# y kept in PSUM, its high part between two halves of the exponentials, the squares' product behind the next scores, output sums one step later, gate first at unit changes

## What was changed

- y stays in `p_intra`: VectorE multiplies by the gate in place there, and the copies that make the high part, the low part and the squares read it from that bank. The next scores therefore wait for the squares to have been taken.
- ScalarE takes the high part of y after four of the eight exponentials; before, it stood after all eight and the gate's SiLU. The squares stay behind the SiLU.
- The squares' product moves from the place behind the output product to the place behind the scores of the same step. It writes into `p_flip`, the bank of the transposed x, so it also waits until ScalarE has copied the transposed x of the next step out of that bank. VectorE reads the sums at the start of a later step.
- The output sums and the inverse root for them come one step later.
- At a unit change TensorE projects the gate first, ScalarE takes its SiLU before the squares, and GpSimd makes the decayed scores before the skip part (c = 0 and c = 4); in the other steps GpSimd's skip part comes behind the two scaled copies of x.

The diff, with unchanged lines cut:

```diff
--- before.py
+++ after.py
@@ -1432,7 +1432,6 @@
         ecum = n.sb("exp_cum", [P, UT, P])
-        y = n.sb("y", [P, UT, P])
         ysq = n.sb("y_squares", [P, UT, P])
@@ -1576,6 +1575,7 @@
                     wait(pe, flip_out, step(g, k))
+                    wait(pe, ms_read, step(g, k) - (1 if c % CPS == 0 else 2))
                     for j in range(UT):
@@ -1589,12 +1589,13 @@
-                def square_sums(g, k, dst):
+                def square_sums(g, k, flips):
...
                     pe.wait_ge(sq_sum, s * 2 + 2)
+                    pe.wait_ge(flip_out, flips)
                     wait(pe, ms_read, s)
-                    pe.matmul(dst[:, 0:1], ysq[:, 0], one[:], start=True, stop=True).then_inc(ms_mm, 1)
+                    pe.matmul(p_flip[:, 0:1], ysq[:, 0], one[:], start=True, stop=True).then_inc(ms_mm, 1)
@@ -1634,8 +1635,7 @@
                         if c == 0:
-                            if first and k == 0:
-                                project_gate(-3)
+                            project_gate(-3 if first and k == 0 else s)
                             conv_event(*convs[0])
@@ -1644,10 +1644,9 @@
                                 project_out(*before)
-                                square_sums(*before, p_inter)
                             else:
                                 project_gate(-1)
-                            project_gate(s)
+                                project_gate(s)
                         else:
@@ -1656,7 +1655,6 @@
                                 wait(pe, skip_sum, n_carries(g, k))
-                                wait(pe, ms_read, s - 1)
                                 for j in range(UT):
@@ -1666,8 +1664,6 @@
                                 project_out(*before)
-                                pe.wait_ge(skip_sum, n_carries(g, k + 1))
-                                square_sums(*before, p_inter)
@@ -1682,7 +1678,7 @@
                         pe.wait_ge(xdt_done, s + 1)
-                        wait(pe, y_done, s)
+                        wait(pe, sq_done, s)
                         for h in range(UNIT_HEADS):
@@ -1690,17 +1686,16 @@
                             project_out(*before)
-                            pe.wait_ge(skip_sum, n_carries(g, k + 1))
-                            square_sums(*before, p_inter)
+                        if before:
+                            square_sums(*before, s + 2 if (k + 1) % CPS else s + 1)
...
                 groups(pe, group)
-                pe.wait_ge(ms_read, GROUPS * STEPS - 1)
+                pe.wait_ge(skip_sum, n_carries(GROUPS, 0))
                 experts.flip(pe, 0)
...
                 project_out(GROUPS - 1, STEPS - 1)
-                pe.wait_ge(flip_out, GROUPS * STEPS)
-                square_sums(GROUPS - 1, STEPS - 1, p_flip)
+                square_sums(GROUPS - 1, STEPS - 1, GROUPS * STEPS)
                 pe.wait_ge(ms_read, GROUPS * STEPS)
@@ -1736,12 +1731,13 @@
                     wait(act, out_done, s)
-                    act.activation(yT[:, 0], y[:], ACT.Copy).then_inc(y_high, 1)
+                    act.activation(yT[:, 0].rearrange("p j t -> p (j t)"), p_intra, ACT.Copy).then_inc(y_high, 1)
...
                 def square_y(g, k):
...
+                    act.wait_ge(y_split, step(g, k) + 1)
                     wait(act, ms_mm, step(g, k))
-                    act.activation(ysq[:], y[:], ACT.Square).then_inc(sq_done, 1)
+                    act.activation(ysq[:].rearrange("p j t -> p (j t)"), p_intra, ACT.Square).then_inc(sq_done, 1)
@@ -1754,14 +1750,15 @@
-                def decay_exps(s, k):
+                def decay_exps(s, k, lo=0, hi=UNIT_HEADS):
...
                     act.wait_ge(arg_done, s + 1)
-                    for h in range(UNIT_HEADS):
+                    for h in range(lo, hi):
                         head = half * UNIT_HEADS + h
                         m = act.activation(decay[:, k % 2, h], decay[:, k % 2, h], ACT.Exp, bias=neg[:, c, head:head + 1])
-                    m.then_inc(exp_done, 1)
+                    if hi == UNIT_HEADS:
+                        m.then_inc(exp_done, 1)
@@ -1801,6 +1798,7 @@
                                     channels_of(e, index, PLAN.conv_parity(before[1], e), s - 1)
+                                silu_gate(s)
                                 square_y(*before)
@@ -1818,16 +1816,17 @@
                                 silu_gate(-1)
-                            silu_gate(s)
+                                silu_gate(s)
                             empty_x(g, k + 1)
...
-                        decay_exps(s, k)
+                        decay_exps(s, k, 0, UNIT_HEADS // 2)
+                        high_y(*before)
+                        decay_exps(s, k, UNIT_HEADS // 2)
                         if c == CPS:
...
                             silu_gate(s)
-                        high_y(*before)
                         square_y(*before)
@@ -1899,15 +1898,16 @@
                 def y_low_part(g, k):
...
                     dve.wait_ge(y_high, step(g, k) + 1)
-                    dve.tensor_tensor(yT[:, 1], y[:], yT[:, 0].bitcast(F32), ALU.subtract).then_inc(y_split, 1)
-
-                def mean_square(g, k, src=p_inter):
+                    dve.tensor_tensor(yT[:, 1].rearrange("p j t -> p (j t)"), p_intra,
+                                      yT[:, 0].rearrange("p j t -> p (j t)").bitcast(F32), ALU.subtract).then_inc(y_split, 1)
+
+                def mean_square(g, k):
                     half, c = divmod(k, CHUNKS)
...
                     if half == 0:
-                        dve.tensor_copy(ssq[:, c:c + 1], src[:, 0:1]).then_inc(ms_read, 1)
+                        dve.tensor_copy(ssq[:, c:c + 1], p_flip[:, 0:1]).then_inc(ms_read, 1)
                         return
-                    dve.tensor_scalar(mean_sq[:, c, 0:1], src[:, 0:1], ssq[:, c:c + 1], 1.0 / GROUP_W,
+                    dve.tensor_scalar(mean_sq[:, c, 0:1], p_flip[:, 0:1], ssq[:, c:c + 1], 1.0 / GROUP_W,
                                       ALU.add, ALU.mult).then_inc(ms_read, 1)
@@ -1935,11 +1935,9 @@
                     dve.wait_ge(sg_done, (s // CPS + 1) * CPS)
-                    wait(dve, y_high, s)
-                    wait(dve, sq_done, s)
                     dve.wait_ge(y_sum, s + 1)
-                    dve.tensor_tensor(y[:], p_intra.rearrange("p (j t) -> p j t", t=P), chunk_of(SG, c // CPS, c % CPS),
-                                      ALU.mult).then_inc(y_done, 1)
+                    tiles = p_intra.rearrange("p (j t) -> p j t", t=P)
+                    dve.tensor_tensor(tiles, tiles, chunk_of(SG, c // CPS, c % CPS), ALU.mult).then_inc(y_done, 1)
@@ -1959,9 +1957,12 @@
                         mine = slice(half * UNIT_HEADS, (half + 1) * UNIT_HEADS)
+                        events = PLAN.events(g, k, last)
+                        older = None if first and k < 2 else (g if k > 1 else g - 1, (k - 2) % STEPS)
+                        if older:
+                            mean_square(*older)
                         if c > 1 and k + 1 < STEPS:
                             arguments(s + 1, k + 1)
-                        events = PLAN.events(g, k, last)
                         if half == 0:
@@ -1976,12 +1977,10 @@
                             y_low_part(*before)
-                        if c == 0 and not (first and k == 0):
-                            mean_square(before[0], before[1] - 1)
                         if c == 0:
                             arguments(s + 1, k + 1)
-                        if k == 0 and not first:
-                            out_sum(g - 1, STEPS - 2)
+                        if older and older[1] >= CHUNKS:
+                            out_sum(*older)
                         if carries(c):
@@ -2000,8 +1999,6 @@
                             arguments(s + 1, 0)
-                        summed = not (first and k == 0) and before[1] >= CHUNKS
-
                         def taps_of(events):
@@ -2020,8 +2017,6 @@
                             out_low_part(g * 2 + half, half)
-                        if not (first and k == 0):
-                            mean_square(*before)
                         if feeds(c):
@@ -2034,8 +2029,6 @@
                         make_y(g, k)
-                        if summed:
-                            out_sum(*before)
                         if last and k >= 2 * CHUNKS - 4:
@@ -2047,7 +2040,7 @@
                 experts.low(dve, 1)
-                mean_square(GROUPS - 1, STEPS - 1, p_flip)
+                mean_square(GROUPS - 1, STEPS - 1)
                 for i in range(NORMED, CHUNKS):
@@ -2104,25 +2097,38 @@
                             pool.wait_ge(group_done, g * 3 + 3)
-                        skip_part(g, k, first)
-                        if k == 0 and not first:
-                            inverse_rms(g - 1, STEPS - 2)
-                        pool.wait_ge(flip_out, s + 1)
-                        if feeds(c):
-
```

(39 more changed lines are left out.)

## The computation

```python
def _L1_attn_ref(input_states, in_proj_w, conv_w, conv_b, dt_bias, A_log, D, norm_w, out_w):
    ...
    proj = input_states @ in_proj_w.T
    gate = proj[..., :INTER]
    xBC = proj[..., INTER:INTER + CONV]
    dt = proj[..., INTER + CONV:]
    ...
    xBC = jax.nn.silu(jnp.moveaxis(conv, 1, 2) + conv_b)
    ...
    y = _ssd(hs, A, Bm, Cm, D, dt, dt_bias).reshape(b, l, INTER)
    g = y * jax.nn.silu(gate)
    gg = g.reshape(b, l, G, GS)
    var = jnp.mean(gg * gg, axis=-1, keepdims=True)
    g = (gg * jax.lax.rsqrt(var + EPS)).reshape(b, l, INTER) * norm_w
    return g @ out_w.T
```

## Baseline

| | |
|---|---|
| time, median of three runs | 2378.64 us |
| the profiled execution's own time | 2379.2 us |
| span of its profile | 2377.5 us |
| busy: TensorE matmuls | 2070.7 us (87%) |
| busy: VectorE, ScalarE, GpSimd | 1677.6, 1429.3, 1341.0 us (71, 60, 56%) |
| granted TensorE clock, mean over the span | 0.948 |

### Profiler output for the unedited kernel

One profiled execution on the slowest core, in us unless ns is written; L12 is line 12 of the kernel. 1 busy time (PEld: TensorE's weight loads), 2 busy tenths in 40 slices (PEclk: granted clock), 3 DMA queues, 4 the chain that ended last, 5 costly groups with the idle time before them and its releaser, 6 DMA issues.

```text
span 2377.5 us, 33832 instructions
## 1 busy us (share of the span) xinstructions
PE 2070.7 (87%) x11288; PEld 1573.5 (66%) x11288; DVE 1677.6 (71%) x2927; ACT 1429.3 (60%) x2692; POOL 1341.0 (56%) x1233
## 2 busy tenths in 40 slices
PE   8899886888988888888888888888888888988768
PEld 4666664666666676667666766666666666766545
DVE  5777564667866787678667866786678667866756
ACT  1666416666666666666666667666666666666521
POOL 4545211556665666666656666656566656666561
PEclk9999987999999999999999999999999999999979
DMA  4000103222222222222222222222222222222200
GB/s 151 1 0 0 46 5 88 84 80 80 72 84 80 80 72 84 81 80 72 86 78 80 72 89 76 85 67 89 76 83 69 89 76 81 71 85 67 76 26 36
DMA packets 125707, 166.05 MB, mean 70 GB/s; under 512 B 37777, under 2 KB 88977, under 8 KB 121330
## 3 DMA queue, kind: packets, MB, share of 16 engines
q1 hardware_dynamic: 125554, 164.11, 21.3%
HBM read 159.88 MB, written 4.20 MB: 69 GB/s over the span
## 4 chain that ended last, share of the span: by engine, by line
ACT 26%; PE 23%; DVE 20%; issue 14%; POOL 5%; SPq 0%; DMA 0%; DVEq 0%; POOLq 0%; ACTq 0%
DVE conv L806 8%; ACT wq_t L1763 8%; PE p_gate_intra L102 7%; PE p_out L102 5%; ACT L1763 5%; ACT L1771 4%; DVE yT L1902 3%; PE p_mix L102 3%; ACT yT L1739 2%; ACT x_and_gate L1771 2%; ACT x_tokens L1732 2%; DVE p_inter_state L1989 2%; DVE x_skip L1994 2%; POOL wq_t L2123 2%; DVE state L1996 2%
## 5 line engine op out<-in xcount | busy, mean ns | idle before, releaser
L102 PE MATMUL p_out<-w_out,yT 128*128 128x512 f32 x1536 | 422.2, 427 | 117.5 <-DVE yT L1902 95.8
L102 PEld LDWEIGHTS p_out<-w_out,yT 128*128 128x128 f32 x1536 | 303.0, 203 | 223.9 <-DVE yT L1902 124.7
L102 PE MATMUL p_gate_intra<-x_high,w_gate 128*128 128x512 f32 x1024 | 369.9, 423 | 5.8 <-ACT x_and_gate L1771 4.6
L102 PE MATMUL p_mix<-x_high,w_x 128*128 128x512 f32 x1024 | 357.5, 411 | 16.4 <-DVE conv L806 15.0
L1902 DVE TENSOR_TENSOR yT<-y,yT 128x512 fp32r<-128x512 f32 x128 | 196.4, 1534 | 230.0 <-ACT yT L1739 229.4
L2123 POOL TENSOR_TENSOR wq_t<-wq_t,cb 128x1024 f32<-128x1024 f32 x128 | 331.1, 2587 | 4.9 <-ACT wq_t L1763 2.0
L2089 POOL TENSOR_TENSOR x_skip<-x_and_gate,group_skip 128x512 f32<-128x512 f32 x128 | 149.9, 1171 | 319.3 <-DVE p_gate_intra L1935 213.1
L1763 ACT ACTIVATE wq_t<-wq_t,minus_cum 128x128 f32<-128x128 f32 x1024 | 313.8, 389 | 8.2 <-DVE wq_t L1892 6.7
L806 DVE SCALAR_TENSOR_TENSOR conv<-p_mix,unit_small,conv 128x511 f32<-128x511 f32 (+2 forms) x384 | 286.3, 746 | 41.8 <-ACT conv L784 32.7
L794 ACT ACTIVATE x_and_gate<-conv 128x512 f32<-128x512 f32 x128 | 80.7, 631 | 382.0 <-DVE conv L806 381.4
L102 PEld LDWEIGHTS p_gate_intra<-x_high,w_gate 128*128 128x128 f32 x1024 | 204.2, 199 | 59.8 <-issue 16.0
(11 more groups left out here) (244 smaller groups left out, 4273.7 us busy)
## 6 DMA issues: line engine op xcount, KB each, us to landing
cum_all<-cum_rows SPq DMA_DIRECT2D x128, 512.0 KB, 3.8
exp_cum<-exp_rows SPq DMA_DIRECT2D x192, 128.0 KB, 3.2
w_staged<-in_w_gate SPq DMA_DIRECT2D x16, 1024.0 KB, 5.3
w_raw_tiles<-in_w_x SPq DMA_DIRECT2D x64, 256.0 KB, 3.2
w_staged<-in_w_out SPq DMA_DIRECT2D x16, 1024.0 KB, 4.9
w_raw_tiles<-in_w_bc SPq DMA_DIRECT2D x16, 256.0 KB, 5.3
x<-in_x SPq DMA_DIRECT2D x1, 2048.0 KB, 18.6
out<-x_and_gate SPq DMA_DIRECT2D x8, 256.0 KB, 2.0
```

Of the source, the lines that this page charges most:

```text
L102: last = pe.matmul(dst, left[a](k), right[b](k), start=k == 0 and n_ == 0, stop=stop and k == tiles - 1 and n_ == 2)
```

## Measured

Faster: a run takes 6.2% less time than it did.

The changed kernel takes 2228.7 us (median of four runs, 2227.8 to 2229.9) against 2377.6 us for the kernel before beside it: a ratio of 0.9375, 95% interval 0.9359 to 0.9392. That is 149 us less; 2219 us was predicted.

The account below looks back on a forecast made before the run. The prediction took TensorE to bound the mixer, busy for 1651.4 of 1890 us. Its terms, 191.7 + 28 - 40 - 20, made a gain of about 160 us, hence 2219 us, range 2165 to 2300.

Parts of the forecast that it names:

- Step 1: TensorE's output product: its waits for y's low part, 95.8 and 19.3 us, go because the high part is taken earlier.
- Step 2: TensorE's squares' product: its waits for GpSimd's sums, 38.7 and 37.9 us, go behind the scores and the gate's product.
- Step 3: TensorE's clock at unit changes: of 56 us lost over 16 of them, half, 28 us, comes back.
- Step 4: New TensorE waits: 40 us for the copy of the next transposed x, 20 us set aside for running ahead of VectorE's taps.
- the four waits: TensorE in the mixer: output product for y's low part, squares' product for GpSimd's sums, two waits each, 191.7 us in all.

## Review

### Why the prediction was right in its time, and where its steps missed

The forecast was 2219 us, in a range of 2165 to 2300; the kernel takes 2228.7 us instead of 2377.6 (ratio 0.9375, 0.9359 to 0.9392).

**Main cause.** A little under half of the gain comes from taking y's high part earlier on ScalarE, after four of the eight exponentials instead of after all of them and the gate's SiLU. With it late again the changed kernel takes 2293.0 us, 64 us more; put alone into the kernel before, it brings 71 us (2305.7 us), and VectorE's wait for the high part falls there from 229.4 to 8.7 us. Of the 149 us, 24 come from y staying in PSUM (with y back in SBUF the changed kernel takes 2252.4 us). GpSimd's new order brings 28 us on top of the early high part in the kernel before (2277.4 us). These three make 71 + 28 + 24 = 123 us, if the 24 us measured in the changed kernel hold there as well; the other 26 us were not assigned to a single part, and the later output sum, the one part that was never undone alone, may hold some of them.

**Step 1: the wait of the output product for y's low part (115 us) goes. Right.** It is gone from TensorE's waits. But its undoing shows that it was not one wait at one place: with the high part late, TensorE waits only 14.8 us for the low part itself, while VectorE waits 363.0 us for the high part and everything behind it in VectorE's order is late.

**Step 2: the wait for the squares (77 us) goes, because their product stands behind the scores and the gate fills the gap at unit changes. The wait went; one reason fell and the other paid for itself only.** With the gate last again the kernel takes 2219.7 us, 9 us faster. With the squares' product back in its old place and bank it takes 2232.9 us, the same within the measurement. The place itself is worth 41 us: with the product behind the scores, but in the bank of the carried state, the kernel takes 2192.0 us. Sharing the bank with the transposed x took 37 of these back, as the product then waits for the copy of the next x. In the kernel with the old place the waits for the squares (37.1 + 14.0 us) are smaller than before, and GpSimd's order is one cause of that: put into the kernel before beside the early high part, it brought them from 104.5 to 86.1 us, and the part that ends with GpSimd's sums from 40.5 to 15.6 us.

**Step 3: the clock gives 28 us, where the gaps at unit changes close. Right in kind, somewhat small, and not at unit changes alone.** In the mixer's stretch TensorE's busy time fell by 53.7 us with nearly the same matmuls, and the granted clock rose from 0.95 to 0.97. By the clock's records in the two traces, TensorE was busy at the lower level of its clock (1.2 instead of 2.4 GHz) for 149.5 us of that stretch before and for 74.6 us after. Half of the difference, 37 us, is an estimate of what the clock gave back; the rest of the 53.7 us is not explained. Of the 149.5 us, 56 lay in the first steps of the units (c = 0), where the prediction looked, and the others elsewhere. The early high part alone, though it took idle time away, left the clock at 0.95.

**Step 4: new waits take back 40 + 20 us. Too small by more than half.** The squares' product waits 97.6 us, where the term was 40: it waits 75 times and 1.3 us on average, where 56 waits of 0.72 us had been counted. The wait of the output product for the output sum, 35.9 us after 1.7 before, was not in the prediction: its 20 us were set aside for VectorE's taps, and its text never used that the sums came a step later. Against that, three waits that were not counted (for the decayed scores, the taps and the next x) shrank by 32 us: the four waits that it called nearly all of TensorE's idle time were four fifths of it, 191.7 of 239 us.

So the sum came out by luck, by errors that cancelled: TensorE lost 90.9 us of idle time and 53.7 us of busy time in the mixer, against the forecast's 132 and 28.

**Where more was to be had.** The change also put in a loss. It moved the output sum ahead of the convolution's taps in VectorE's order, while GpSimd makes the inverse root for it only behind the scaled copies and the skip part. VectorE waits 71.4 us for it, 27.9 before, and the second half of the sum then lies beside GpSimd's 2.4 us product and takes 2156 ns instead of 1027. With GpSimd's old order and the root behind the copies the kernel takes 2304.4 us; with that order and the root at the head of the step, 2175.0 us. That the old order costs 76 us in the changed kernel is therefore the price of the late root and not of the order: the one edit of the root's place undoes it and 54 us more. The new order with the root at the head was not tried, so it stays open how much of the 54 us is the root's there.

### What to carry to other kernels

In a program of in-order engines a wait on the busiest engine is often the end of a chain that starts in another engine's order: undo the parts one at a time, since a part that is placed right at the wait may not be what closed it. Undo the halves of such a part one at a time as well: the squares' product gained 41 us by its place and lost 37 by the bank that it was moved to, and undone as a whole it looked worthless. When a consumer is moved earlier in its engine's order, move its producer too: in GpSimd's old order, a 0.5 us root taken from behind three products to the head of the step gained 129 us, more than any part of this change. Count the clock on all gaps, not on the largest alone: the largest, at the unit changes, held 56 of the 149.5 us at the lower clock here.

### What the runs showed of the hardware

In these traces VectorE's operations with two tensors in SBUF stretch beside GpSimd's. The low part of y took 1534 ns on average with y in SBUF in the kernel before and 686 ns with y in PSUM. The second half of the output sum has both of its tensors in SBUF. In the changed kernel 63 of the 64 began while a GpSimd product ran, and every one of them ended 0.54 to 0.56 us after that product's end, however much of it was left: the one at 981.27 us, beside a product that ran to 982.73, ended at 983.27. The one that met no product took 0.75 us. So most of its work seems to have begun only when the product was done. The first half, with one tensor in PSUM, took 0.75 us right beside the same product, and no more in any of the 64.

The Trainium skill, page "SBUF — State Buffer", section "Who interferes with whom", says that a VectorE instruction with two SBUF inputs contends with a GpSimd instruction that reads SBUF, and that an exclusive lock holds the later one up. The traces here agree, and show that moving one operand to PSUM takes the instruction out of it. ScalarE's copy of y was shorter from PSUM as well, 576 ns against 622.
